# A feature tower on one core: a new plan for VectorE, tiles 41 and 30 units apart, gathers awaited in fives

## The diff under test

The parts of w7 change from five (30, 5, 30, 1 and 5 units) to four (30, 1, 10 and 30), which puts the narrow parts side by side. An odd tile begins 41 units behind the even one, and the next even tile 30 units behind that; there are 325 units in all. A gather group is 5 fields, no longer 10, both in what VectorE and ScalarE wait for and in what GpSimd waits for before it overwrites. `score` and `absum` have two copies, one for each parity of the tile. In the plan, the dots are a list of their own, and may run ahead of the rest of the pooling of the tile before; the costs, the time of the first product and the pace of the slabs are other numbers.

```diff
-PARTS = [(0, COARSE, 0), (3, 5, 0), (1, COARSE, 0), (2, 1, 0), (3, 5, 5)]
-PART_AT = [0, 30, 35, 65, 66]
+PARTS = [(0, COARSE), (2, 1), (3, COARSE // 3), (1, COARSE)]
+PART_AT = [0, 30, 31, 41]
...
-STAGGER = PART_AT[2]
+STAGGER = PART_AT[3]
...
-FG = 10
+FG = 5
...
-HALF = FG
-HALVES = 2 * NFG
+HALF = 2 * FG
+HALVES = NFG
...
-HEAD_ABS = FG
+HEAD_ABS = 2 * FG
...
-COST = {"dots": 39, "wsums": 46, "slab": 32, "mask": 15, "normalise": 10, "pooled": 10}
-CROSS, UNIT, GATHER, LOAD_W7, LOAD_SLAB = (0, 7, 14), (0, 28, 55), 145, 20, 33
-FIRST_CROSS, GATHERED = 120, -350
+COST = {"dots": 40, "wsums": 45, "slab": 32, "mask": 15, "normalise": 8, "pooled": 9}
+CROSS, UNIT, GATHER, LOAD_W7, LOAD_SLAB = (0, 8, 14), (0, 29, 57), 70, 20, 33
+FIRST_CROSS, GATHERED, FIRST_GATHER, PACE = 85, -410, 63, 75
...
-    pool = [item for t in range(1, TILES) for item in pool_items(t)]
+    dots = [("dots", t, h) for t in range(1, TILES) for h in range(HALVES)]
+    rest = [item for t in range(1, TILES) for item in
+            [("mask", t, 0), ("normalise", t, 0)] + [("wsums", t, h) for h in range(HALVES)] + [("pooled", t, 0)]]
...
-            item = kind, t, h = pool[npool]
-            at = landed.get((t, h // 2), 1e9) if kind == "dots" else 0
+        if rest:
+            item, at = rest[0], 0
+            kind, t, h = item
...
+        if dots and dots[0][1] <= rest[0][1] + 1:
+            when = landed.get(dots[0][1:], 1e9)
+            if dots[0][1] == rest[0][1] or at > now and when <= now:
+                item, at = dots[0], when
...
-        wanted = max(0, (u - UNITS - 4) * 172 // (TOTAL - UNITS - 7))
+        wanted = max(0, (u - UNITS - 4) * PACE // 100)
...
-        absum = sb("absum", [P, FIELDS])
+        absum = sb("absum", [P, 2, FIELDS])
...
-        score = sb("score", [P, 2, FIELDS])
+        score = sb("score", [P, 2, 2, FIELDS])
...
-                if half % 2 == 0:
-                    dve.wait_ge(gathered[t % 2][half // 2], gathers(t))
+                dve.wait_ge(gathered[t % 2][half], gathers(t))
```

More of the change, by code:

```diff
@@ L26 @@
 LEFT = EMB - 2 * P - THIRD
-PARTS = [(0, COARSE, 0), (3, 5, 0), (1, COARSE, 0), (2, 1, 0), (3, 5, 5)]
-PART_AT = [0, 30, 35, 65, 66]
+PARTS = [(0, COARSE), (2, 1), (3, COARSE // 3), (1, COARSE)]
+PART_AT = [0, 30, 31, 41]
 PHASE_ROWS = [P, P, COARSE * LEFT, 3 * THIRD]
-UNITS = sum(n for _, n, _ in PARTS)
+UNITS = sum(n for _, n in PARTS)
 CHUNKS = UNITS * FINE
-STAGGER = PART_AT[2]
+STAGGER = PART_AT[3]
 STARTS = [UNITS * (t // 2) + STAGGER * (t % 2) for t in range(TILES)]
@@ L82, in phase_of @@
 def phase_of(u):
-    phase, _, first = PARTS[part_of(u)]
-    return phase, u % UNITS - PART_AT[part_of(u)] + first
+    return PARTS[part_of(u)][0], u % UNITS - PART_AT[part_of(u)]
 def rows_of(u):
@@ L113, in wsums_before @@
     return t * 2 * FIELDS - (FIELDS if t else 0)
-COST = {"dots": 39, "wsums": 46, "slab": 32, "mask": 15, "normalise": 10, "pooled": 10}
-CROSS, UNIT, GATHER, LOAD_W7, LOAD_SLAB = (0, 7, 14), (0, 28, 55), 145, 20, 33
-FIRST_CROSS, GATHERED = 120, -350
-def pool_items(t):
-    return ([("dots", t, h) for h in range(HALVES)] + [("mask", t, 0), ("normalise", t, 0)]
-            + [("wsums", t, h) for h in range(HALVES)] + [("pooled", t, 0)])
+COST = {"dots": 40, "wsums": 45, "slab": 32, "mask": 15, "normalise": 8, "pooled": 9}
+CROSS, UNIT, GATHER, LOAD_W7, LOAD_SLAB = (0, 8, 14), (0, 29, 57), 70, 20, 33
+FIRST_CROSS, GATHERED, FIRST_GATHER, PACE = 85, -410, 63, 75
 def plan():
@@ L132, in plan @@
     pool_ticks, loads = {}, [(0, "w7", u) for u in range(RING)]
-    pool = [item for t in range(1, TILES) for item in pool_items(t)]
+    dots = [("dots", t, h) for t in range(1, TILES) for h in range(HALVES)]
+    rest = [item for t in range(1, TILES) for item in
+            [("mask", t, 0), ("normalise", t, 0)] + [("wsums", t, h) for h in range(HALVES)] + [("pooled", t, 0)]]
     slabs = [("slab", t, s) for t in range(TILES) for s in range(SLABS)]
-    now = c = npool = abs_tick = mask_at = normalise_at = 0
+    now = c = abs_tick = normalise_at = 0
+    mask_at = {}
     begun, ended = {}, {-1: FIRST_CROSS, -2: 0, -3: 0}
@@ L138, in plan @@
     gather_end = GATHERED
-    for t, j in [(1, j) for j in range(NFG)] + [(2, 0), (2, 1)]:
-        gather_end += 125
+    for t, j in [(1, j) for j in range(NFG)] + [(2, j) for j in range(LAB_FIELDS // FG)]:
+        gather_end += FIRST_GATHER
         landed[t, j] = gather_end + 20
@@ L153, in plan @@
             due = FIRST_CROSS if c < 2 else begun[c - 2] + 0.45 * UNIT[len(active(c - 2))]
-            held = npool < len(pool) and c > STARTS[pool[npool][1]] - 8
+            held = bool(rest) and c > STARTS[rest[0][1]] - 8
             if now >= due and not held:
@@ L164, in plan @@
         item, at = None, 1e9
-        if npool < len(pool):
-            item = kind, t, h = pool[npool]
-            at = landed.get((t, h // 2), 1e9) if kind == "dots" else 0
-            if (kind == "mask" and u < mask_at or kind == "normalise" and u < normalise_at
+        if rest:
+            item, at = rest[0], 0
+            kind, t, h = item
+            if (kind == "mask" and u < mask_at.get(t, 1e9) or kind == "normalise" and u < normalise_at
                     or kind == "pooled" and t > 1 and u < STARTS[t - 1] - 4):
                 at = due
+        if dots and dots[0][1] <= rest[0][1] + 1:
+            when = landed.get(dots[0][1:], 1e9)
+            if dots[0][1] == rest[0][1] or at > now and when <= now:
+                item, at = dots[0], when
         slab, slab_at = None, 1e9
@@ L181, in plan @@
                 slab_at = max(slab_at, due)
-        wanted = max(0, (u - UNITS - 4) * 172 // (TOTAL - UNITS - 7))
+        wanted = max(0, (u - UNITS - 4) * PACE // 100)
         urgent = False
         if item:
-            left = sum(COST[kind] for kind, t, _ in pool[npool:] if t == item[1])
-            urgent = held or left > (STARTS[item[1]] - 9 - u) * (UNIT[2] - CROSS[2]) * 0.8
+            left = sum(COST[kind] for kind, t, _ in dots + rest if t == rest[0][1])
+            urgent = held or left > (STARTS[rest[0][1]] - 9 - u) * (UNIT[2] - CROSS[2]) * 0.8
         if item and at <= now and (urgent or nslab >= wanted or slab_at > now):
@@ L199, in plan @@
             continue
[L200 to L203, removed]
+        if kind == "dots":
+            dots.pop(0)
+            for n in range(h * FG, (h + 1) * FG):
                 if t > 1 or n >= HEAD_ABS:
                     abs_tick = max(abs_tick + 1, (u + 1) * FINE)
[L206 to L209, removed]
+                    pool_ticks.setdefault(abs_tick, []).append(("abs", t, n))
+            if h == HALVES - 1:
+                pool_ticks.setdefault((u + 1) * FINE + 1, []).append(("exp_scores", t, 0))
+                mask_at[t] = max(u + 1, abs_tick // FINE + 1)
+            continue
+        rest.pop(0)
+        assert u <= STARTS[t] - 8, (item, u)
         if kind == "mask":
@@ L214, in plan @@
             weighed[t, h] = now
-            if h % 2 and t + 1 < TILES and (t + 1, h // 2) not in landed:
+            if t + 1 < TILES and (t + 1, h) not in landed:
                 gather_end = max(gather_end, now) + GATHER
-                landed[t + 1, h // 2] = gather_end + 25
+                landed[t + 1, h] = gather_end + 25
         if kind == "pooled" and t == TILES - 1:
@@ L502, in _ @@
                     used = (n // FG + 1) * FG
-                    pool.wait_ge(wsum_done, used)
-                    pool.wait_ge(diag_used, used)
+                    pool.wait_ge(wsum_done, (used + 1) // 2 * 2)
+                    pool.wait_ge(diag_used, used // 2 * 2)
                 gather(1, n)
@@ L545, in dots @@
                     row(ROWS_BEFORE["dots", t, half] + i, row_of(t, n), score_u[:, head, 0:EMB],
-                        score[:, head, n:n + 1])
+                        score[:, t % 2, head, n:n + 1])
             def then(t, k):
@@ L552, in mask @@
                 dve.wait_ge(abs_done, FIELDS * (t + 1))
-                dve.tensor_scalar(empty[:], absum[:], 0.0, None, ALU.is_equal).then_inc(chain, 1)
+                dve.tensor_scalar(empty[:], absum[:, t % 2, :], 0.0, None, ALU.is_equal).then_inc(chain, 1)
                 dve.wait_ge(exp1_done, 2 * (t + 1))
@@ L557, in mask @@
                 for head in range(2):
-                    dve.copy_predicated(score[:, head, :], empty[:], pads[:]).then_inc(chain, 1)
+                    dve.copy_predicated(score[:, t % 2, head, :], empty[:], pads[:]).then_inc(chain, 1)
                 then(t, 4)
-                dve.tensor_reduce(top, score[:], AX_X, ALU.max).then_inc(chain, 1)
+                dve.tensor_reduce(top, score[:, t % 2], AX_X, ALU.max).then_inc(chain, 1)
                 then(t, 5)
@@ L929, in sum_abs @@
                 act.activation(abs_junk[:, n % 2, :], row_of(t, n), ACT.Abs,
-                               accum_out=absum[:, n:n + 1]).then_inc(abs_done, 1)
```

(5 more changed lines are left out.)

## What the kernel has to compute

```python
def _attn_pool(x, mask, w_a, b_a, w_b):
    score = jnp.exp((x @ w_a + b_a) @ w_b)
    score = jnp.where(mask == 0, PAD, score)
    p = jax.nn.softmax(score, axis=1)
    return jnp.einsum('bne,bn->be', x, p[..., 0])
mask = jnp.sign(jnp.sum(jnp.abs(x), axis=2))[..., None]
q1 = _attn_pool(x, mask, w1, b1, w2)
q2 = _attn_pool(x, mask, w3, b3, w4)
h = jnp.concatenate([q1, q2], axis=1) @ w5 + b5
f6 = h @ w6 + b6
iu, ju = jnp.triu_indices(E, k=1)
g = (v @ v.T)[iu, ju]
cross = h[:, iu] * h[:, ju] * g
f7 = cross @ w7 + b7
out8 = jnp.concatenate([f6, f7], axis=1) @ w8 + b8
return jnp.einsum('bu,bku->bk', out8, label_embedding)
```

## Baseline

| | before |
|---|---|
| median of 3 executions | 2163.55 us (2161.53 to 2180.71) |
| profiled execution, its own time | 2163.85 us |
| its span | 2162.1 us |
| granted TensorE clock, mean share | 0.903 |
| TensorE busy | 1733.6 us (80%) |
| VectorE busy | 1712.8 us (79%) |
| ScalarE busy | 1006.2 us (47%) |
| GpSimd busy | 481.7 us (22%) |
| moved by DMA | 558.51 MB, mean 258 GB/s |

### Its profile

One profiled execution on the slowest core, in us unless ns is written; L12 is line 12 of the kernel. 1 busy time (PEld: TensorE's weight loads), 2 busy tenths in 40 slices (PEclk: granted clock), 3 DMA queues, 4 the chain that ended last, 5 costly groups with the idle time before them and its releaser, 6 DMA issues.

```text
span 2162.1 us, 26152 instructions
## 1 busy us (share of the span) xinstructions
PE 1733.6 (80%) x7184; PEld 1265.2 (59%) x7184; DVE 1712.8 (79%) x5958; ACT 1006.2 (47%) x3077; POOL 481.7 (22%) x405
## 2 busy tenths in 40 slices
PE   2060887977969999999997799969998999988511
PEld 1040555755747777767775577747776777765311
DVE  2472897877649999888998599958998789866797
ACT  0360857536524663446553376525744444444300
POOL 6627051381361003230037100830000000000000
PEclk9575999998979999999999899979999999999855
DMA  7314685564458778787777767777659899999993
GB/s 226 106 35 114 201 308 176 166 200 134 151 185 315 295 300 315 299 307 291 261 252 283 264 226 259 232 255 263 239 180 390 353 359 393 365 362 369 386 392 126
DMA packets 96955, 558.51 MB, mean 258 GB/s; under 512 B 16465, under 2 KB 16611, under 8 KB 71211
## 3 DMA queue, kind: packets, MB, share of 16 engines
q1 hardware_dynamic: 77515, 495.17, 61.7%
q0 software_dynamic: 19280, 61.67, 9.9%
q10 hardware_dynamic: 16, 0.00, 0.0%
HBM read 556.78 MB, written 0.00 MB: 258 GB/s over the span
## 4 chain that ended last, share of the span: by engine, by line
PE 56%; DVE 22%; another core or an unknown queue 7%; issue 5%; DMA 5%; ACT 3%; SPq 1%; DVEq 0%; ACTq 0%
PE acc L818 49%; DVE junk L537 12%; DVE qa L580 7%; DMA w_sb<-in_w 4%; DVE prod L619 3%; PE coarse L681 2%; ACT prod L985 1%; ACT abs_junk L929 1%; DMA z<-in_ctx 1%; PE acc L712 1%; PE misc L746 1%; PE acc L739 1%; PE acc L726 0%; PE acc L727 0%
## 5 line engine op out<-in xcount | busy, mean ns | idle before, releaser
L818 PE MATMUL acc<-w_sb,prod 128*128 128x300 f32 (+1 forms) x5680 | 1556.8, 424 | 166.4 <-ACT prod L985 89.6
L818 PEld LDWEIGHTS acc<-w_sb,prod 128*128 128x128 f32 (+1 forms) x5680 | 1054.2, 193 | 526.4 <-issue 174.7
L985 ACT ACTIVATE prod<-prod,g_all 128x256 f32<-128x256 f32 (+4 forms) x1595 | 681.8, 473 | 417.5 <-DVE prod L619 388.9
L489 POOL DMA_INDIRECT x<-in_tbl,ids_sb x376 | 457.1, 1216 | 934.2 <-DVE qa L580 782.0
L619 DVE TENSOR_TENSOR prod<-fine,coarse 128x1280 f32<-128x1280 f32 (+4 forms) x319 | 424.9, 1337 | 268.4 <-PE coarse L681 170.1
L537 DVE SCALAR_TENSOR_TENSOR junk<-lab,out 128x300 f32<-128x300 f32 x1056 | 423.9, 466 | 10.2 <-DMA lab<-in_labels 10.1
L537 DVE SCALAR_TENSOR_TENSOR junk<-x,score_u 128x300 f32<-128x300 f32 x752 | 303.5, 466 | 32.9 <-DVE junk L537 27.9
L580 DVE SCALAR_TENSOR_TENSOR qa<-x,ex,qa 128x300 f32<-128x300 f32 x674 | 303.3, 524 | 0.0
L537 DVE SCALAR_TENSOR_TENSOR junk<-x,out 128x300 f32<-128x300 f32 x544 | 216.4, 466 | 0.0
L929 ACT ACTIVATE abs_junk<-x 128x300 bf16<-128x300 f32 x376 | 165.2, 440 | 17.2 <-ACT abs_junk L929 9.9
L875 ACT ACTIVATE fine<-misc 128x512 f32<-128x512 f32 (+6 forms) x66 | 32.5, 493 | 284.8 <-remote 107.5
(11 more groups left out here) (83 smaller groups left out, 552.5 us busy)
## 6 DMA issues: line engine op xcount, KB each, us to landing
w_sb<-in_w SPq DMA_DIRECT2D x319, 750.0 KB
lab<-in_labels SPq DMA_DIRECT2D x132, 1200.0 KB
x<-in_labels SPq DMA_DIRECT2D x68, 1200.0 KB, 8.7
x<-in_tbl,ids_sb POOLq DMA_INDIRECT x376
prod<-in_v_i SPq DMA_DIRECT2D x1, 710.0 KB
prod<-in_v_j SPq DMA_DIRECT2D x1, 710.0 KB
w_sb<-in_w SPq DMA_DIRECT2D x1, 703.1 KB
top_sb<-in_top SPq DMA_DIRECT2D x1, 512.0 KB
```

The costliest lines, as they stand in the source:

```text
L489: pool.indirect_dma_start(out=row_of(t, n), out_offset=None, in_=tables[n], in_offset=bass.IndirectOffsetOnAxis(ap=ids_sb[:, t, n:n + 1], ...
L818: last = pe.matmul(acc[:, t % 3, 0:EMB], prod[0:rows, u % RING, m, t % 2 * P:(t % 2 + 1) * P], w7_sb[0:rows, u % RING, m * EMB:(m + 1) * EMB],
L985: act.activation(chunk, chunk, ACT.Copy, scale=g_all[0:rows, pair:pair + 1]).then_inc(chunk_ready, 1)
```

## Timing with the edit

New time over old: 0.9727, so faster.

| | before | after |
|---|---|---|
| median | 2166.45 us (10 runs, 2157.77 to 2180.71) | 2107.86 us (10 runs, 2102.28 to 2114.72) |
| ratio, 95% interval | | 0.9727 [0.9703, 0.9752] |
| profiled execution, its own time | 2163.85 us | 2105.51 us |
| its span | 2162.1 us | 2103.1 us |
| granted clock, mean share | 0.903 | 0.92 |

The account below looks back on a forecast made before the run. No single engine was taken to bound the kernel; its ends and hand-overs did. 2163.55 - 17 - 12 - 22 = 2112 us, 8 in 10 between 2045 and 2172 us.

Parts of the forecast that it names:

- The head: Before the first product: three groups of ten tile 1 rows planned where there were four; 10 x 1.67 = 17 us saved.
- The distance: At the loop's start and end: six two-tile units become twelve one-tile units, costing 4 us instead of 16; 12 us saved.
- The tail: Slabs from about 2026 to 2148 us: 14 of them, 44 us, move into the loop; half counted, 22 us saved.
- The charge: In the loop, where VectorE is so full: only half of the moved slabs' 44 us counted as saved, 22 us.
- The waits without a named releaser: While the gathers run, such as 31.77 us at 1170 us: left as they are, no saving counted.
- The way to a slower kernel: Tiles 30 units apart: 158 us for about 200 us of VectorE work; about 2240 us; slower by over 1%: 0.12.

## Looking back

### Why the prediction was right in its time and wrong in most of its reasons

The time was right: 2112 us predicted, 2107.86 us measured. The main cause of the gain is the cost that the plan puts on a unit (five chunks of the weight w7), 2.9 us with one tile and 5.7 us with two in place of 2.8 and 5.5 us. Put alone into the kernel before (with 0.8 us for 0.7 us for a product of one tile), these costs made it 2.2% faster (2104.11 us, ratio 0.9784 [0.9744, 0.9824]), of the 2.7% of the whole change (0.9727 [0.9703, 0.9752]); the changed kernel without them kept only 1.2% (0.9877 [0.9785, 0.9968]). The two do not add up to the whole as separate parts would. The 0.6% between 0.9784 and 0.9727, whose intervals overlap, stay unassigned among the other numbers, the dots (scores of the next tile) that may run ahead, and the waits for gathers in groups of five. With these waits back in tens the changed kernel took 2120.78 us (0.9865 [0.9793, 0.9937]); inside the new plan the fives may thus be worth nearly as much as the costs, and the one traced execution does not show how.

How the costs work: from the product of unit 71 to that of unit 284 a unit took 6.16 us before, and the plan, which thought 5.5, gave VectorE too little between two products. VectorE stood waiting for its next product there for 160.0 us; with the new costs alone 123.1 us, in the changed kernel 88.2 us, in the changed kernel with the old costs 153.4 us. Slabs (scans of 8 label rows, 3.13 us each) fill part of those waits, so fewer are left for the tail behind the last product (136.6 to 108.4 us with the costs alone). That is one part. The other, with the costs alone, is that units 71 to 284 took 32.3 us less although 8 slabs more lay in them. TensorE idled 29.4 us less there (53.9 us, before 83.3), and the trace shows where: the fifty gathers of a tile, which ran on end before with 26.5 us of TensorE idle, came in tens with pauses and 4.0 us idle, as the plan now spread the weighted sums that release them. In the changed kernel this part does not show: the last two runs of fifty gathers still go on end, and its stretch of units 71 to 284, 19.5 us shorter than before, was 9.0 us shorter still with the old costs. What shortens that stretch there comes from the other parts of the change, and no run assigns it.

Point by point:

- The head: the prediction took 17 us for ten rows fewer ahead of the first product, at 1.67 us a row. The first product did come 17.4 us earlier. But the step from there to the end failed: alone, the earlier first product (21.5 us) brought nothing (ratio 1.0025 [0.999, 1.006]). The rows were only put off; VectorE works through them during the one-tile units, and the first two-tile unit began at 353.75 us where before it began at 351.3 us. A shorter head counts only if the work that was put off finds idle time. The 1.67 us is a mean over rows at 0.4 us, rows mostly above 2 us and a wait; the ten rows were worth 21.5 us where nothing else changed.
- The distance: the prediction took 12 us: six two-tile units become twelve one-tile units, six at the end for 16 us and six at the start that run while VectorE pools tile 1. That effect is there, unit 71 begins 46.3 us earlier than with the old distance, but it is all paid back. The last one-tile units took 21.7 us more, and the middle, for which the sum had nothing, 24.6 us more. With the old distance the changed kernel was as fast (2097.73 us, 0.975 [0.9672, 0.9828]). Of the 24.6 us, 17.5 are idle time of TensorE: around the last two runs of fifty gathers it idled for 12.7 and 17.0 us, with the old distance for 1.7 us, where the fifty came spread out, and 10.0 us.
- The tail: the prediction moved 14 slabs, 44 us, out of it and charged half, 22 us, to the loop. The plan moved 12, and the tail lost 27.2 us, not 12 x 3.13 = 37.6, because VectorE now waits 11.0 us for the last tile's out8 (ScalarE copies it at 2011.42 us, 17.7 us after the last product), which these slabs need. The charge was the mis-sized term. In the changed kernel the new costs move 15 slabs, and the loop takes 14 us more for them (9.0 in units 71 to 284, 5.2 in the last one-tile units), under a third of their 47 us, because they go into waits. And the move was put down to the pace and the distance; worked out from the code, the plan before with the new pace alone still leaves 39 slabs, with the new distance alone 42, with the new unit costs alone 30.
- The waits without a named releaser were left as they are. The longest on the chain was 31.8 us before and 18.3 us after.
- The way to a slower kernel, TensorE waiting some 40 us in each gap of 30 units, did not come: by the starts of the products the first three gaps of 30 units took 188.0 to 193.2 us. That is 30 to 35 us over the 158 us of its sum, but at the 6.16 us a unit of the kernel before they would have taken 184.8 us, so the short gaps cost 3 to 8 us each.

So the sum came out right by luck, because errors cancelled: the head, the way to unit 71 and the last one-tile units gave 17.4 + 15.4 - 20.6 = 12.2 us together where 29 were credited, and the middle and the tail 19.5 + 27.2 = 46.7 us where 22 were.

### What to carry to other kernels

Where a static plan lays one engine's side work between the steps of another, check the cost put on a step against what a step takes in the trace: a cost too low leaves the side work for the end and the engine idle in between. Here 0.1 to 0.2 us on three costs were worth 2.2%; whether the full 6.16 us would do better was not tried. Look also at what the side work releases: the same fifty gathers cost TensorE 26.5 us on end and 4.0 us spread out. Before a saving at the start is counted, follow the work that was put off to where it runs. A credit is read over the whole span: the longer distance gave 46 us up to unit 71 and gave them back by the end.

### What the runs showed of the hardware

Long waits lie inside the bursts of gathers, and the trace does not show their cause. Before, in the timeline from 1174 us (start us, us, engine, line, operation, idle before and its releaser), ScalarE waits for transposes that the trace puts 28 us earlier, and goes on 4.3 us after the record of the last gather ends:

```profile
1174.09 0.60 PE L695 MATMUL misc<-ident,dup 128*126 128x128 f32 x4
...
1196.76 0.95 POOL L489 DMA_INDIRECT x<-in_tbl,ids_sb  x1 [0.30 <-issue]
1202.04 0.60 ACT L875 ACTIVATE fine<-misc 126x512 f32<-126x512 f32 x1 [31.79 <-remote]
```

The burst of the next tile does the same: its last gather and ScalarE, before.

```profile
1428.27 0.95 POOL L489 DMA_INDIRECT x<-in_tbl,ids_sb  x1 [0.30 <-issue]
```

```profile
1433.51 0.60 ACT L875 ACTIVATE fine<-misc 126x512 f32<-126x512 f32 x1 [31.75 <-remote]
```

In that burst TensorE does not stand still; it crawls. One matmul of w7 follows the other after 2.1 to 2.8 us, with nothing to wait for in the profile, where 20 of them take 5.05 us in the chain:

```profile
1419.95 0.66 PE L818 MATMUL acc<-w_sb,prod 128*128 128x300 f32 x1 [1.44 <-issue]
1422.08 0.66 PE L818 MATMUL acc<-w_sb,prod 128*128 128x300 f32 x1 [1.48 <-issue]
1424.87 0.66 PE L818 MATMUL acc<-w_sb,prod 128*128 128x300 f32 x1 [2.13 <-issue]
```

With the unit costs put back into the changed kernel a wait of 26.4 us lies in a burst too (TensorE's matmuls crawl there in the same way, from 1164.71 to 1183.59 us):

```profile
1190.12 0.51 ACT L988 ACTIVATE prod<-prod,g_all 126x256 f32<-126x256 f32 x1 [26.42 <-DVE prod L622]
```

With the new unit costs alone ScalarE's longest wait between 1150 and 1450 us was 13.4 us; in an earlier burst, from 471 us, it still waited 34.5 us. That the gathers slow what the other engines issue is not shown; no run changed the gathers alone. The Trainium skill, page "Perfetto Trace Analysis", section "Tensor Engine Instruction (MATMUL, LD_WEIGHTS)", says that the end of a TensorE record is estimated from the size of the instruction, not observed. So part of the 28 us between these transposes and the copy that waits for them may lie before their real end; no run here shows it.

Rows of VectorE during gathers take very different times too. In the head of the kernel before they average 1.67 us (from 150 to 200 us VectorE ran 60 instructions, which are 30 rows, while GpSimd was busy for 37.86 us), but up to 162 us rows follow each other at 0.39 to 0.47 us, and from there on at 0.9 to 3.5 us, most of them above 2 us, with a gather issued about every 1.25 us in both:

```profile
160.98 0.46 DVE L537 SCALAR_TENSOR_TENSOR junk<-lab,score_u 128x300 f32<-128x300 f32 x1
161.37 0.08 DVE L537 DVE_READ_ACCUMULATOR junk<-lab,score_u 128x1 f32 x1
161.37 0.46 DVE L537 SCALAR_TENSOR_TENSOR junk<-lab,score_u 128x300 f32<-128x300 f32 x1
...
168.33 0.47 DVE L537 SCALAR_TENSOR_TENSOR junk<-lab,score_u 128x300 f32<-128x300 f32 x1 [1.33 <-issue]
169.03 0.08 DVE L537 DVE_READ_ACCUMULATOR junk<-lab,score_u 128x1 f32 x1 [0.23 <-issue]
170.43 0.47 DVE L537 SCALAR_TENSOR_TENSOR junk<-lab,score_u 128x300 f32<-128x300 f32 x1 [1.32 <-DVE junk L537]
```

In the loop, inside the burst from 1116 us, rows follow each other at 0.39 us:

```profile
1185.14 0.47 DVE L537 SCALAR_TENSOR_TENSOR junk<-lab,out 128x300 f32<-128x300 f32 x1
1185.35 1.08 POOL L489 DMA_INDIRECT x<-in_tbl,ids_sb  x1 [0.30 <-issue]
1185.53 0.08 DVE L537 DVE_READ_ACCUMULATOR junk<-lab,out 128x1 f32 x1
1185.53 0.47 DVE L537 SCALAR_TENSOR_TENSOR junk<-lab,out 128x300 f32<-128x300 f32 x1
```

So a gather under way is not enough to slow a row; what does stays open.
